# Last projections by tile, score biases moved into TensorE's pauses, the first row maximum ahead of the statistics, and all copies of turned pieces on ScalarE

### What does this kernel compute?

```python
x = x + L0_attn(layernorm(x))            # a linear recurrence over 64 steps, 16 heads of 8, then out_w
x = x + L0_xattn(layernorm(x), ctx)      # cross attention, below
x = x + L0_ffn(layernorm(x))             # 1 shared and 8 gated experts, 128 -> 256 -> 128

def L0_xattn(Q, ctx):
    q = rope((Q @ Wq.T).reshape(b, s, 16, 8));  k = rope((ctx @ Wk.T)...);  v = (ctx @ Wv.T)...
    scores = einsum('bnhd,bmhd->bhnm', q, k) / sqrt(8)
    scores = where(pad and causal, scores, -inf)
    attn = softmax(scores, axis=-1)
    return einsum('bhnm,bmhd->bnhd', attn, v).reshape(b, s, d) @ Wo.T + bo
```

### What was edited?

The state products of the last row pair are cut by token tile: GpSimd makes (3, 0) in two pieces of 128 columns, and TensorE projects both rows of tile 0 and then both of tile 1. The bias matmuls of banks 1, 2 and 5 stand ahead of the last projections, those of 3 and 4 behind them, that of 7 between the two q products and that of 6 ahead of the scores of tile 1; for this, q's and the turned tiles' places in PSUM change, and q's matmuls lean on the bias's `start=True`. On VectorE `row_max(0)` comes directly behind the rotations, ahead of the second norm's statistics. On TensorE `shift(0)` comes ahead of the scores of tile 1. The copy of turned piece 1 goes from VectorE to ScalarE, between the exponentials of pieces 2 and 3, and turned pieces 3 and 4 use the banks of 0 and 1 again.

```diff
-DVE_COPIES = (1,)
-ACT_COPIES = tuple(n for n in range(NP) if n not in DVE_COPIES)
...
-POOL_READS = [(0, 0, 2), (1, 0, 2), (2, 0, 1), (2, 1, 2), (3, 0, 1)]
+POOL_READS = [(0, 0, 2), (1, 0, 2), (2, 0, 1), (2, 1, 2)]
...
-        x1_bank = [bank[6][:, 0:D], bank[7][:, 0:D]]
-        qx_bank = [b[:, 0:256].rearrange("q (n d) -> q n d", n=2) for b in (bank[4], bank[5])]
-        turn_bank = [bank[0], bank[2], bank[4], bank[6], bank[7]]
+        x1_bank = [bank[6][:, 256:384], bank[6][:, 384:512]]
+        qx_bank = [b[:, 256:512].rearrange("q (n d) -> q n d", n=2) for b in (bank[4], bank[7])]
+        turn_bank = [bank[0], bank[2], bank[3], bank[0], bank[2]]
+        turn_bank_free = {3: 0, 4: 1}
...
-        inv_bank = [bank[0][:, 0:128], bank[6][:, 0:128]]
+        inv_bank = [bank[6][:, 0:128], bank[7][:, 0:128]]
...
+            pool.wait_ge(state_done, step_of(SCANS, IP - 1, 0))
+            for t in range(NT):
+                pool.tensor_tensor(prod[:, IP - 1, 0, tile(t)], state[:, IP - 1, 0, tile(t)], qT[:, tile(t)], ALU.mult).then_inc(pool_prod_done, 1)
...
             exp_piece(1)
             turn_piece(0)
             exp_piece(2)
+            turn_piece(1)
             exp_piece(3)
             exp_piece(4)
             turn_piece(2)
...
+            def project_last(t):
+
+                r = IP - 1
+                pe.wait_ge(w_gamma_ready, HD)
+                pe.wait_ge(pool_prod_done, len(POOL_READS) + t + 1)
+                mm(attn_bank[t], w_gamma[:, 2 * r, :], prod[:, r, 0, tile(t)], start=False, stop=False, skip_group_check=True)
+                pe.wait_ge(prod_done, t + 1)
+                mm(attn_bank[t], w_gamma[:, 2 * r + 1, :], prod[:, r, 1, tile(t)], start=False, stop=True, skip_group_check=True).then_inc(attn_mm, 1)
...
-            for r in range(1, IP):
+            for r in range(1, IP - 1):
                 for i in range(2):
                     project(r, i)
 
-            pe.wait_ge(state_done, len(SCANS))
+            pe.wait_ge(vblk_done, PAIRS * SIDES)
+            score_bias_under(1)
+            pe.wait_ge(state_done, step_of(SCANS, 2, 1))
+            score_bias_under(2)
+            score_bias_under(5)
+            for t in range(NT):
+                project_last(t)
+
+            score_bias_under(3)
             pe.wait_ge(most_done, 1)
-
-            for t in range(NT):
+            score_bias_under(4)
+
+            def q_product(t):
+
                 pe.wait_ge(xT_done[1], t + 1)
+                if t == 1:
+                    score_bias_under(7)
                 for n in range(2):
-                    m = mm(qx_bank[t][:, n, :], wq_c[:, n, :], xT[1][:, tile(t)], start=True, stop=True, skip_group_check=True)
+                    m = mm(qx_bank[t][:, n, :], wq_c[:, n, :], xT[1][:, tile(t)], start=False, stop=True, skip_group_check=True)
                 m.then_inc(q_mm, 1)
 
             for t in range(NT):
+                q_product(t)
+            for t in range(NT):
                 turn(x1_bank[t], xT[1][:, tile(t)], ident).then_inc(x1_turned, 1)
-            pe.wait_ge(vblk_done, PAIRS * SIDES)
-            for g in range(1, GROUPS):
-                score_bias_under(g)
...
             def turn_probs(n):
                 j, g0, g1 = PIECES[n]
                 pe.wait_ge(probs_done, n + 1)
+                if n in turn_bank_free:
+                    wait_copied(turn_bank_free[n])
...
             cross_residual(0)
             score(0)
 
-            pe.wait_ge(q_rot, NT)
-            for g in range(2):
-                score_bias_under(GROUPS + g)
             cross_residual(1)
+            shift(0)
             pe.wait_ge(stat_done[1], NT)
-            for g in range(2, GROUPS):
-                score_bias_under(GROUPS + g)
+            score_bias_under(6)
             score(1)
-            shift(0)
             shift(1)
             turn_probs(0)
...
-            for t in range(NT):
-                dve.wait_ge(x1_turned, t + 1)
-                norm_stats(1, t)
...
-            norm_var(1, 0)
-            scale_var(0)
...
             row_max(0)
+            dve.wait_ge(x1_turned, NT)
+            for t in range(NT):
+                norm_stats(1, t)
+            norm_var(1, 0)
+            scale_var(0)
             row_max(1)
             norm_var(1, 1)
             row_max(2)
...
-            def turn_piece(n):
-                j, g0, g1 = PIECES[n]
-                dve.wait_ge(probs_turned, n + 1)
-                dve.tensor_copy(probsT[:, j, g0:g1], turn_bank[n].rearrange("q (k e n) -> q k e n", k=2, e=SIDES)[:, 0:g1 - g0]).then_inc(probsT_by_dve, 1)
-
-            for n in DVE_COPIES:
-                turn_piece(n)
             sum_up(0)
```

More of the change, by code:

```diff
@@ L284, in build @@
         probsT_done = sem("probsT_done")
-        probsT_by_dve = sem("probsT_by_dve")
         av_mm = sem("av_mm")
@@ L605, in project @@
                 pe.wait_ge(w_gamma_ready, 2 * r + i + 1)
-                last = r == IP - 1 and i == 1
-                if not last:
-                    pe.wait_ge(pool_prod_done, step_of(POOL_READS, r, i))
+                pe.wait_ge(pool_prod_done, step_of(POOL_READS, r, i))
                 for t in range(NT):
[L610 to L614, removed]
+                    mm(attn_bank[t], w_gamma[:, 2 * r + i, :], prod[:, r, i, tile(t)], start=False, stop=False, skip_group_check=True)
+            def project_last(t):
[5 more added lines that the diff above has]
+                mm(attn_bank[t], w_gamma[:, 2 * r + 1, :], prod[:, r, 1, tile(t)], start=False, stop=True, skip_group_check=True).then_inc(attn_mm, 1)
             for t in range(NT):
@@ L701, in shift, with wait_copied @@
                 m.then_inc(pe_shifted, 1)
+            def wait_copied(n):
+                pe.wait_ge(probsT_done, n + 1)
             def turn_probs(n):
@@ L710, in turn_probs @@
                 tr.then_inc(probs_turned, 1)
[L712 to L717, removed]
             def values(pieces):
@@ L733, in spread_inv @@
                 pe.wait_ge(inv_widened, j + 1)
-                wait_copied((0, 3)[j])
                 mm(inv_bank[j], inv_wide[:, j].rearrange("q h d -> q (h d)"), ident, start=True, stop=True,
@@ L771, in _ @@
             cross_out(0)
-            keep_busy(BUSY["between_cross"], bank[7])
+            keep_busy(BUSY["between_cross"], bank[3])
             cross_out(1)
```

### What does the profiler show before the change?

One profiled execution on the slowest core, in us unless ns is written; L12 is line 12 of the kernel. 1 busy time (PEld: TensorE's weight loads), 2 busy tenths in 40 slices (PEclk: granted clock), 3 DMA queues, 4 the chain that ended last, 5 costly groups with the idle time before them and its releaser, 6 DMA issues.

```text
span 58.0 us, 1273 instructions; the slowest of 8 cores (57.2 to 58.0 us)
## 1 busy us (share of the span) xinstructions
PE 52.3 (90%) x450; PEld 42.4 (73%) x450; DVE 40.9 (71%) x118; ACT 27.9 (48%) x70; POOL 26.1 (45%) x40
## 2 busy tenths in 40 slices
PE   4999999999967999986999599999999999999930
PEld 1334588689956965754784179999999999999920
DVE  0975159999992499987958733499997966743840
ACT  0370343399998980489799944403404214044000
POOL 5715780087969703389556997960170000000000
PEclk9999999999999999999999999999999999999998
DMA  0595999999998400000000000000000000000002
GB/s 0 164 261 82 354 336 298 274 320 356 295 333 316 189 13 12 0 0 6 11 0 0 0 0 0 0 0 0 0 11 0 0 0 0 0 0 0 0 25 65
DMA packets 1896, 5.39 MB, mean 93 GB/s; under 512 B 355, under 2 KB 1123, under 8 KB 1763
## 3 DMA queue, kind: packets, MB, share of 16 engines
q1 hardware_dynamic: 1597, 5.05, 27.9%
q10 hardware_dynamic: 294, 0.28, 2.2%
HBM read 5.20 MB, written 0.13 MB: 92 GB/s over the span
## 4 chain that ended last, share of the span: by engine, by line
PE 69%; DVE 14%; issue 6%; ACT 3%; POOL 2%; DVEq 0%; ACTq 0%
PE banks L784 23%; PE banks L845 14%; PE banks L556 8%; DVE banks L917 5%; DVE state L925 4%; PE banks L699 3%; PE banks L727 3%; ACT probs L508 2%; PE banks L708 2%; PE banks L689 2%; PE banks L573 2%; PE banks L670 2%; PE banks L612 2%; PE banks L646 2%; PE banks L735 1%
## 5 line engine op out<-in xcount | busy, mean ns | idle before, releaser
L546 ACT ACTIVATE silu<-banks 128x512 f32<-128x512 f32 x9 | 5.4, 598 | 14.0 <-PE banks L784 14.0
L784 PE MATMUL banks<-x_hi,w_in_hi 128*128 128x256 f32 x36 | 10.9, 303 | 0.0
L784 PE MATMUL banks<-x_hi,w_in_lo 128*128 128x256 f32 x36 | 10.1, 281 | 0.0
L784 PE MATMUL banks<-x_lo,w_in_hi 128*128 128x256 f32 x36 | 10.0, 282 | 0.0
L1079 DVE TENSOR_TENSOR hid<-banks,silu 128x512 f32<-128x512 f32 (+1 forms) x10 | 6.3, 635 | 5.0 <-ACT silu L546 3.7
L389 POOL TENSOR_TENSOR w_in_lo<-w_in,w_in_hi 128x512 fp32r<-128x512 f32 x6 | 7.6, 1274 | 4.5 <-DVE weight L1125 3.2
L845 PE MATMUL banks<-w,hid 128*128 128x128 f32 x72 | 9.4, 275 | 0.0
L845 PEld LDWEIGHTS banks<-w,hid 128*128 128x128 f32 x72 | 8.8, 191 | 0.0
L784 PEld LDWEIGHTS banks<-x_hi,w_in_hi 128*128 128x128 f32 x36 | 6.8, 189 | 0.1
L784 PEld LDWEIGHTS banks<-x_hi,w_in_lo 128*128 128x128 f32 x36 | 6.8, 189 | 0.0
L784 PEld LDWEIGHTS banks<-x_lo,w_in_hi 128*128 128x128 f32 x36 | 6.7, 188 | 0.0
(11 more groups left out here) (138 smaller groups left out, 96.1 us busy)
## 6 DMA issues: line engine op xcount, KB each, us to landing
w_in<-in_w_in SPq DMA_DIRECT2D x3, 768.0 KB, 9.5
w<-in_w SPq DMA_DIRECT2D x1, 1152.0 KB, 15.0
outp<-in_outp SPq DMA_DIRECT2D x1, 704.0 KB, 5.8
kv<-in_kv SPq DMA_DIRECT2D x1, 256.0 KB, 5.3
cross<-in_cross SPq DMA_DIRECT2D x1, 224.0 KB, 6.2
wqkv<-in_wqkv ACTq DMA_DIRECT2D x1, 192.0 KB, 5.5
x<-in_x SPq DMA_DIRECT2D x1, 128.0 KB, 2.4
out<-x SPq DMA_DIRECT2D x2, 64.0 KB, 1.6
```

The source lines that it names most:

```text
L546: act.activation(silu[:, e % 2], h1_bank[e % 2].rearrange("q (f n) -> q f n", f=FCH), ACT.Silu).then_inc(silu_done, 1)
L784: return mm(dst[:, TOK * f:TOK * f + TOK], w[:, e, which, 128 * f:128 * f + 128], x_part[:, :], start=start, stop=stop, skip_group_check=True)
```

### How long did it take before?

| what | before |
|---|---|
| median of 3 runs | 59.92 us (59.69 to 60.06) |
| the profiled execution | 59.71 us, span 58.0 us on the slowest core |
| TensorE (PE) busy | 52.3 us, 90% |
| VectorE (DVE) busy | 40.9 us, 71% |
| ScalarE (ACT) busy | 27.9 us, 48% |
| GpSimd (POOL) busy | 26.1 us, 45% |
| PE's share of the chain that ended last | 69% |

### Did it help?

New time over old: 1.0056, so slower.

The changed kernel takes 60.21 us (median of 20 runs, 59.95 to 60.78) beside 59.88 us before: a ratio of 1.0056, 95% interval 1.0032 to 1.0079, so 0.2 to 0.5 us slower. The forecast was 59.45 us.

The account below looks back on a forecast made before the run. The chain was taken to run almost wholly through TensorE to the second shift, then ScalarE. 0.55 - 0.59 + 0.35 gave about 0.3 us, up to 0.6; taking 0.45, 59.92 became about 59.45 us, range 58.95 to 59.95.

Parts of the forecast that it names:

- q should start about 0.45 us earlier: TensorE's last projections: tile 0 needs four instructions instead of six and GpSimd's first product is half as wide; 0.45 us gained.
- Five of seven biases leave the chain, 0.55 us: TensorE's chain up to the second shift: five of seven biases, 0.11 us each, go into pauses, saving 0.55 us.
- TensorE stands still for about 0.45 us for the first maximum: TensorE at shift(0): it waits for the first maximum (0.64 us), following the rotations at about 20.5; 0.45 us lost.
- The added copy costs 0.59 - 0.35 = 0.24 us on ScalarE: ScalarE after the second exponential's start: one more copy of 0.59 us, less 0.35 us idle before the last two copies.
- The way to slower: Tile 1's scores behind shift(0) and first maximum: the wait eats the biases' gain, the copy costs 0.24 us; 60.15 us.
- slack: Row sums, after VectorE loses a copy: claimed to have time to spare; no size given.
- moves by the same amount: Everything behind y_raw of tile 1 (table load, norm, experts): same order, shifted equally, so 59.92 becomes about 59.45 us.

### Why was the prediction wrong?

Times behind the scan are medians of the eight cores, counted from the start of the first 128x512 scan, which comes ahead of all that the change touches; the division is VectorE's last step on tile 1 of the attention.

The main cause: putting the first maximum ahead of the statistics and the first shift ahead of the scores of tile 1 costs 0.60 us up to the division of tile 1, and the rest of the change gives only 0.41 us. With that order alone put back, the division came 18.04 us behind the scan; with the whole change 18.64, before it 18.45. What in the main sets the division is the start of the second exponential, the one of tile 0's second half: in the kernel before, the changed one and six variants of it, it lies 5.7 to 5.9 us ahead of the division.

- **"q should start about 0.45 us earlier": right in kind, too large.** The products that make q started 0.34 us earlier (6.49 us behind the scan, 6.83 before), ScalarE's copies ahead of them 0.25 us (6.07 and 6.32) and the rotations 0.31 us (7.24 and 7.55). The first scores gained 0.37 us.
- **"Five of seven biases leave the chain, 0.55 us": this step failed.** The projections and the biases together were to give 1.00 us. With the order alone put back they brought the second exponential forward from 12.77 to 12.35, 0.42 us. The chain before ran through TensorE without a gap, and I took every matmul removed for time won. But VectorE stood close behind. With the same order as before, the first maximum started at 9.45 us in place of 9.62, only 0.17 us earlier: the rotations ahead of it on VectorE had kept only 0.16 us of their gain (the second rotation's add at 8.51 in place of 8.67), because GpSimd held up an add of the first, as told in the last section. And the first shift now started 0.83 us behind the start of that maximum (10.28 - 9.45), as in the changed kernel (9.87 - 9.03), whose trace names the maximum as what TensorE waited for; before the change it was 1.05 us (10.67 - 9.62). By this equal distance, TensorE's lighter load ended in a wait for VectorE.
- **"TensorE stands still for about 0.45 us for the first maximum": right in size, in part by luck.** The trace shows 0.47 us. But the maximum was to follow the rotations at about 20.5 us, 8.4 us behind the scan; it started at 9.03, once the scores of tile 0 were there. TensorE came to the wait later too: 9.40 us behind the scan (22.30 - 0.47 - 12.43), where the forecast's figures give about 8.6. In all the order cost 0.52 us from the first scores to the second exponential (4.58 us, and 4.06 with the order put back); how this divides between the wait and the shifts' split into two groups was not measured. Against a true gain of 0.42 us that leaves 0.10 us lost: the second exponential started at 12.87 us, where the forecast had it 0.55 us earlier than before.
- **What the early shift bought was of no use.** The first exponential came 0.78 us earlier (23.55 - 12.43 = 11.12 us behind the scan, 23.98 - 12.08 = 11.90 before), but the second had to wait, and ScalarE stood idle for 1.06 us between them. The scores of tile 1 started 0.97 us later than before.
- **"The added copy costs 0.59 - 0.35 = 0.24 us on ScalarE": wrong.** With the old order the kernel with the copy on ScalarE and the one with it on VectorE reached the division at 18.04 and 18.03 us. The step went by row lengths and by the bracketed idle time, and both mislead, as rows overlap. From start to start a copy of this size held ScalarE for 0.48 us in the kernel before (25.43 to 25.91), not for the 0.59 us of its row. Counted so, the copy ahead of the last two left 0.95 - 0.48 = 0.47 us free (27.38 to 28.33), not 0.35: ScalarE waited there for TensorE's turns. The added copy fits into that time, at a cost of 0.01 us. With the new order, VectorE is late and the copy is better on ScalarE (18.64, and 18.77 us with it put back on VectorE).
- **The way to slower that the forecast named** (the wait eats the gain of the biases, then the copy costs 0.24 us, 60.15 us) had the right first half; its second did not happen. From the second exponential to the division it was 5.77 us, where the kernel before and the one with the order put back have 5.68 and 5.69: about 0.09 us more. This goes with the late row sums of tile 1, to which the forecast gave slack: they were spread at 17.83 us behind the scan in place of 17.31; with half of the scores of tile 1 put ahead of the first shift they came at 17.10, and this stretch was 5.69 us again.
- **Everything behind the raw output of tile 1 "moves by the same amount": right from the division on.** From there to VectorE's last add it was 25.43 us before and after. Between the two, though, 0.49 us passed (18.15 and 18.64) in place of 0.41 (18.04 and 18.45), which is most of the 0.09 us just named.

The trace has 0.19 us of the slowing, and the measured ratio says 0.33 us with an interval down to 0.19. The start of the scan scatters by up to a microsecond between cores (11.40 to 12.43 us as changed); whether the change touches that stays open.

Nor is one half of the order guilty alone. With only TensorE's part put back the division came at 18.80 us, with only VectorE's at 19.04: the scores of tile 1 have to be early, and both the first shift and the statistics can hold them back.

### What carries over to other kernels?

A chain that runs through one engine without a gap does not say that each instruction taken out is won: look at when the next engine's result would be there, and count only up to that. Price an added instruction from its start to the next one's start: here the rows of a copy ran 0.11 us into the next. Before a step of the first tile is put ahead of the second tile's work, ask which exponential, copy or store really sets the end. Here it was the second, and the first, 0.78 us earlier, bought nothing.

### What did the runs show that was not expected?

- **A VectorE add held by GpSimd.** The add that ends the first rotation takes 0.29 us before, and 0.45 us after, where it runs into GpSimd's two subtractions (2.50 us): it ended 0.15 us behind them (20.13 + 0.45 = 20.58, and 17.93 + 2.50 = 20.43). With the order put back it was 0.41 us and ended 0.16 us behind them (20.08 and 19.92). In 55 of the 56 core traces of the kernels with the earlier projections it ended 0.14 to 0.16 us behind them and took 0.40 to 0.45 us; in the one core where it started after their end it took 0.29 us. The Trainium skill, "SBUF — State Buffer", section "SBUF: two separate sides", says that a VectorE instruction with two inputs in SBUF and a GpSimd instruction that reads SBUF contend for one port pair, and that the later one waits for the whole of the other. The traces agree: the add ends with GpSimd's work and not at a time of its own. About 0.15 us of the rotations' gain went there (0.31 us at their start, 0.16 us at the second one's add). No run has the add without the subtractions, so what it costs the kernel is not shown.
- **Half the score matmuls take as long as all of them.** The sixteen score instructions of a tile, over four groups of 32 rows, took 0.69 us, eight over two groups 0.66. The Trainium skill, "TensorE: Matmul & The Clock Gate", section "Part 3: Packing small matmuls — row/col tiling", says that matmuls in different 32-row tiles run side by side. These rows agree: splitting the set by row groups gave up the overlap and freed no time.
